# Attention tiles: the output projection and the norms of a tile moved into the key blocks of the next

### What does this kernel compute?

```python
def _L0_cond_ref(x, attn_bias, mask, g_in, null_attn_bias, null_kv, Wq, Wkv, Wo, g_out):
    xn = layernorm(x, g_in)
    q = (xn @ Wq).reshape(b, n, H, DH).transpose(0, 2, 1, 3) * scale
    k, v = split(xn @ Wkv)
    k = jnp.concatenate([nk, k], axis=1)      # nk, nv: one null key and value
    v = jnp.concatenate([nv, v], axis=1)
    sim = jnp.einsum('bhid,bjd->bhij', q, k) + bias
    sim = jnp.where(causal_mask, neg, sim)
    sim = jnp.where(mask_p[:, None, None, :], sim, neg)
    attn = jax.nn.softmax(sim, axis=-1)
    out = jnp.einsum('bhij,bjd->bhid', attn, v).transpose(0, 2, 1, 3).reshape(b, n, INNER)
    return layernorm(out @ Wo, g_out)

# next, in _L0_ffn_ref
rms = jnp.sqrt(jnp.mean(xf * xf, axis=-1, keepdims=True) + EPS)
xn = xf / rms * norm_weight
logits = xn @ router_weight.T + router_bias
```

### What was edited?

The projection of a finished tile leaves `after` and stands in each key block of the next tile, between the score products and the first turn; the norms leave `queries` and stand in each key block too, in two parts: `first_norm` ahead of DVE's wait for ALPHA, `second_norm` between the update of the sums and the adds of `pO`. ACT's two roots move along: one behind ALPHA, one behind the last `keep`. A tile with two key blocks makes projection and norms twice, with the same result. `turn_heads` now writes `pO`, the null scores go to `pT`. The unseen row has no product of its own: O is filled with nv and goes through `turn_heads` ahead of the first tile, then through the projection of the first key block. In `after`, the logits' turn is ahead of the head turn. The dead rows' transfer starts from a copy of the row, and ACT waits for it in the next tile's `rows_out`, where DVE waited for it before.

```diff
-            nv2 = sb("nv2", [P, 2, DH], into=ph)
-            nv2T = sb("nv2T", [P, P], into=ph)
...
             def keys_values_act(act):
                 act.wait_ge(att_in, 16 * ATT_LOADS)
-                act.activation(nv2[:], repeat(nv[:], 2), ACT.Copy).then_inc(nv2_ready, 1)
-                act.wait_ge(nv2_turned, 1)
-                act.activation(nv2T[:], pn[:, 0:P], ACT.Copy).then_inc(nv2_kept, 1)
                 act.wait_ge(moments, 8)
...
             def keys_values_pe(pe):
...
-                pe.transpose(pn[:, 0:P], nv2[:].rearrange("p a d -> p (a d)"), ident[:]).then_inc(nv2_turned, 1)
...
-                    ins = pe.matmul(pn[:, 0:D], nv2T[:], wo_sb[:, c], start=(c == 0), stop=(c == FC - 1))
...
                     def queries(b, qt, nq):
...
-                        pe.wait_ge(f_step, nq * FSTEP + 1)
                         for c in range(FC):
-                            ins = pe.matmul(pO[:, 0, 2 * c:2 * c + 2], qT[:, c], nk2[:], start=True, stop=True)
+                            ins = pe.matmul(pT[:, 0, 2 * c:2 * c + 2], qT[:, c], nk2[:], start=True, stop=True)
...
                     def keys(b, qt, kt, nq, nk):
...
+                        pe.wait_ge(k_done, done(nk * 2))
+                        project(nq)
...
                         def weigh(g):
+                            if g == 0:
+                                pe.wait_ge(f_step, nk * FSTEP + 1)
                             pe.wait_ge(pt_ready, nk * 4 + g + 1)
...
                     def after(b, qt, nq, nk):
                         pe.wait_ge(sc_ready, done(nk * 4 + 4))
-                        turn_row(nq)
+                        turn_row(nk)
+                        route(nq)
+                        turn_logits(nq)
                         turn_heads(nq + 1)
-                        route(nq)
-                        project(nq + 1)
-                        turn_logits(nq)
-
-                    tiles = pe.snap(live_tiles(pe, "pe_att", queries, keys, after))
-                    turn_row(tiles)
+
+                    turn_heads(0)
+                    blocks = pe.alloc_register("pe_blocks")
+                    tiles = pe.snap(live_tiles(pe, "pe_att", queries, keys, after, blocks))
+                    project(tiles)
+                    turn_row(done(pe.snap(blocks)))
...
+                    def rows_out(n):
+
                         with act.If(n < 1):
+                            act.activation(unseen[:], row[:], ACT.Copy).then_inc(dead_kept, 1)
+                            act.wait_ge(dead_kept, 1)
                             act.dma_start(table[0:B * N, 0:D].rearrange("(t p) d -> p t d", p=P),
+                                          repeat(unseen[:], T)).then_inc(dead_rows, 16)
+                        with act.If(n > 0):
+                            act.wait_ge(dead_rows, 16)
+                            act.dma_start(table[ds(act.snap(last) * P, P), 0:D], row[:]).then_inc(row_out, 16)
...
                     def queries(b, qt, nq):
-                        root(nq, 9)
                         act.wait_ge(q_proj, nq + 1)
...
-                        root(nq, 22)
-                        dead_rows_out(nq)
...
                         act.activation(st[:, ALPHA], st[:, DIF], ACT.Exp).then_inc(alpha_ready, 1)
+                        root(nk, 9)
                         keep(3)
+                        root(nk, 22)
+
+                    def heads_high(n):
+                        act.wait_ge(ot_done, n * 2 + 2)
+                        act.activation(OT[:, FC // 2:FC].rearrange("p c q -> p (c q)"), pO[:, 1], ACT.Copy).then_inc(ot_high, 1)
...
-                    dve.tensor_copy(pO[:, 0, 0:D], unseen[:]).then_inc(o_proj, 1)
+                    dve.wait_ge(att_in, 16 * ATT_LOADS)
+                    dve.tensor_copy(O[:], repeat(nv[:], H)).then_inc(o_ready, 1)
+                    turned(0)
...
                     def queries(b, qt, nq):
-                        dve.wait_ge(ot_done, nq * 2 + 2)
                         dve.memset(st[:, LEN], 1.0).then_inc(q_step, 1)
+                        dve.wait_ge(ot_done, nq * 2 + 2)
                         dve.tensor_copy(O[:], repeat(nv[:], H)).then_inc(q_step, 1)
-                        norms(nq, nq + 1)
...
                         put(17, dve.tensor_copy(st[:, MAX], st[:, TMAX]))
+                        first_norm(nk)
                         dve.wait_ge(alpha_ready, nk + 1)
                         put(18, dve.tensor_tensor(O[:], O[:], bcast(st[:, ALPHA], DH), ALU.mult))
                         put(19, dve.tensor_tensor(st[:, LEN], st[:, LEN], st[:, ALPHA], ALU.mult))
                         dve.wait_ge(k_step, done(at + 19))
                         put(20, dve.tensor_tensor(st[:, LEN], st[:, LEN], st[:, RS], ALU.add))
+                        second_norm(nk, nq)
...
-                        turned(nq + 1)
                         router(nq)
                         keep(nq)
-                        dve.wait_ge(dead_kept, 2)
-                        dve.wait_ge(dead_rows, 16)
+                        turned(nq + 1)
+                        dve.wait_ge(dead_kept, 3)
```

More of the change, by code:

```diff
@@ L230, in _, with live_tiles @@
                 dve.wait_ge(mask_step, 5)
-        def live_tiles(eng, name, on_tile, on_keys=None, after=None):
-            nq, nk = eng.alloc_register(name + "_nq"), eng.alloc_register(name + "_nk")
+        def live_tiles(eng, name, on_tile, on_keys=None, after=None, blocks=None):
+            nq, nk = eng.alloc_register(name + "_nq"), blocks or eng.alloc_register(name + "_nk")
             eng.reg_mov(nq, 0)
@@ L283, in moe_kernel @@
             pO = ps("pO", [P, 2, 512], ph)
-            pt, pk, pv, pn = [pS[:, n] for n in range(4)]
+            pt, pk, pv = [pS[:, n] for n in range(3)]
             (q_proj, q_ready, null_done, q_step, bias_in, staged, comb_ready, bias_ready, s_done, sc_ready, k_step, p_ready,
@@ L407, in _ @@
                     keys_values_sp(sp)
-                    sp.sem_inc(ot_done, 2)
-                    for s in (o_ready, ot_ready, ot_high):
-                        sp.sem_inc(s, 1)
+                    sp.sem_inc(row_out, 16)
                     sp.sem_inc(sc_ready, 5)
@@ L480, in _ @@
                     pe.wait_ge(wq_in, 16)
+                    pe.wait_ge(wo_in, 16)
                     def queries(b, qt, nq):
@@ L600, in keys @@
                         act.activation(st[:, ALPHA], st[:, DIF], ACT.Exp).then_inc(alpha_ready, 1)
+                        root(nk, 9)
                         keep(3)
+                        root(nk, 22)
+                    def heads_high(n):
+                        act.wait_ge(ot_done, n * 2 + 2)
+                        act.activation(OT[:, FC // 2:FC].rearrange("p c q -> p (c q)"), pO[:, 1], ACT.Copy).then_inc(ot_high, 1)
                     def after(b, qt, nq, nk):
                         columns(nq)
-                        act.wait_ge(ot_done, nq * 2 + 4)
-                        act.activation(OT[:, FC // 2:FC].rearrange("p c q -> p (c q)"), pT[:, 1], ACT.Copy).then_inc(ot_high, 1)
+                        heads_high(nq + 1)
+                        rows_out(nq)
                         dead_logits(nq)
-                        rows_out(nq, table[ds(act.snap(last) * P, P), 0:D], row[:])
                         act.reg_mov(last, b * QT + qt)
-                    tiles = act.snap(live_tiles(act, "act_att", queries, keys, after))
-                    root(tiles, 9)
-                    root(tiles, 22)
+                    heads_high(0)
+                    blocks = act.alloc_register("act_blocks")
+                    tiles = act.snap(live_tiles(act, "act_att", queries, keys, after, blocks))
+                    root(act.snap(blocks), 9)
+                    root(act.snap(blocks), 22)
                     columns(tiles)
-                    dead_rows_out(tiles)
+                    rows_out(tiles)
                     dead_logits(tiles)
-                    rows_out(tiles, table[ds(act.snap(last) * P, P), 0:D], row[:])
                     act.wait_ge(dead_rows, 16)
@@ L763, in after @@
                         dve.tensor_tensor(O[:], O[:], bcast(st[:, RL], DH), ALU.mult).then_inc(o_ready, 1)
-                        turned(nq + 1)
                         router(nq)
                         keep(nq)
-                        dve.wait_ge(dead_kept, 2)
-                        dve.wait_ge(dead_rows, 16)
+                        turned(nq + 1)
+                        dve.wait_ge(dead_kept, 3)
                         dve.reg_mov(last, b * QT + qt)
-                    tiles = dve.snap(live_tiles(dve, "dve_att", queries, keys, after))
-                    norms(tiles, tiles + 1)
+                    blocks = dve.alloc_register("dve_blocks")
+                    tiles = dve.snap(live_tiles(dve, "dve_att", queries, keys, after, blocks))
+                    first_norm(dve.snap(blocks))
+                    second_norm(dve.snap(blocks), tiles)
                     router(tiles)
```

(2 more changed lines are left out.)

48 lines of the change are left out of this document (17 added, 31 removed).

### Where does the old version spend its time?

The page is one execution under the profiler, slowest core; times in us unless marked ns, Lnnn a source line. Parts: engine busy times, 40 slices in busy tenths (PEclk is TensorE's granted clock), DMA queues, the critical chain, the costliest instruction groups (busy, mean ns, idle before and its releaser), DMA issues. The chain is left out here.

```text
span 882.5 us, 14235 instructions
## 1 busy us (share of the span) xinstructions
PE 694.8 (79%) x4385; PEld 636.3 (72%) x4386; DVE 474.9 (54%) x1023; ACT 336.0 (38%) x739; POOL 395.0 (45%) x515
## 2 busy tenths in 40 slices
PE   0777777511699999399989989978888989898991
PEld 0676667501699889387778867768778989898991
DVE  3353554478311111256877788866647855565760
ACT  1243445110133323124233332316746556475660
POOL 2222202000145445423554657636747665755873
PEclk9756675655799999769999999999999989898996
DMA  7870490040089994594000102006496463562222
GB/s 236 136 182 14 108 325 0 6 117 4 13 273 320 299 308 121 161 321 148 25 24 25 36 25 74 1 15 212 129 354 148 119 188 82 138 206 46 42 45 31
DMA packets 91760, 111.56 MB, mean 126 GB/s; under 512 B 9632, under 2 KB 80672, under 8 KB 91296
## 3 DMA queue, kind: packets, MB, share of 16 engines
q1 hardware_dynamic: 75072, 90.74, 33.4%
q0 software_dynamic: 11536, 14.30, 9.5%
q10 hardware_dynamic: 5072, 5.52, 1.9%
HBM read 93.84 MB, written 17.32 MB: 126 GB/s over the span
## 5 line engine op out<-in xcount | busy, mean ns | idle before, releaser
L1941 POOL DMA_INDIRECT out<-nyg,si x51 | 88.6, 1737 | 20.5 <-issue 20.2
L121 POOL TENSOR_TENSOR held<-ones 128x1 f32<-128x1 f32 x137 | 45.8, 334 | 116.2 <-ACT nyg L2034 53.8
L2042 ACT ACTIVATE nh<-npH,c_sb 128x288 f32<-128x288 f32 x128 | 62.1, 502 | 39.1 <-PE npH L2003 36.9
L1358 POOL DMA_INDIRECT nG<-ytab,gi x54 | 63.9, 1184 | 14.6 <-issue 13.0
L2081 DVE CAST nhh<-nh 128x576 fp32r<-128x576 f32 x64 | 33.0, 516 | 66.6 <-ACT nh L2042 66.6
L1851 DVE SCALAR_TENSOR_TENSOR xc<-pY,W,xc 128x264 f32<-128x264 f32 x160 | 67.3, 483 | 2.7 <-PE pY L1622 2.7
L1551 POOL TENSOR_TENSOR hidl<-sums,hidh 128x512 fp32r<-128x512 f32 x40 | 56.1, 1403 | 23.5 <-ACT hidh L1731 23.5
L1611 PE MATMUL pU<-xparts,gparts 128*128 128x512 f32 x240 | 65.5, 409 | 1.1 <-DVE xparts L1782 1.1
L1611 PE MATMUL pG<-xparts,gparts 128*128 128x512 f32 x240 | 64.1, 403 | 2.5 <-ACT sums L1711 2.5
L1786 DVE SCALAR_TENSOR_TENSOR sums<-sums 128x512 f32<-128x512 f32 x40 | 40.9, 1023 | 42.2 <-ACT sums L1711 41.7
L1104 PEld LDWEIGHTS mpH<-mXT,w_sb 128*128 128x128 f32 x512 | 61.2, 196 | 1.8 <-DVE mXT L1135 1.1
(11 more groups left out here) (412 smaller groups left out, 1891.8 us busy)
## 6 DMA issues: line engine op xcount, KB each, us to landing
w_sb<-in_w SPq DMA_DIRECT2D x32, 1024.0 KB, 8.3
w_sb<-in_v SPq DMA_DIRECT2D x30, 1024.0 KB, 9.8
bias_sb<-in_bias SPq DMA_DIRECT2D x4, 1024.0 KB, 14.2
gw<-in_wgate SPq DMA_DIRECT2D x17, 128.0 KB, 2.2
gw<-in_wup SPq DMA_DIRECT2D x17, 128.0 KB, 2.3
ytab<-xc SPq DMA_DIRECT2D x2, 1056.0 KB, 5.1
acc<-zrow SPq DMA_DIRECT2D x1, 2056.0 KB, 24.6
sums<-acc SPq DMA_DIRECT2D x4, 514.0 KB, 6.0
```

What stands on the lines that cost most here:

```text
L121: pool.tensor_tensor(held[:, n:n + 1], ones[:, 0:1], ones[:, 0:1], ALU.mult)
L1358: pool.indirect_dma_start(G[:, n], None, ytab, bass.IndirectOffsetOnAxis(ap=gi3[:, n:n + 1], axis=0)).then_inc(gathered, 16)
L1941: pool.indirect_dma_start(result, bass.IndirectOffsetOnAxis(ap=si3[:, n:n + 1], axis=0), yg[:, n], None, bounds_check=B * N - 1, oob_is_er ...
L2042: act.activation(h[:, c], pH[:, c % HBANKS, 0:WIDE], ACT.Gelu_apprx_tanh, bias=c1_sb[:, e, c:c + 1]).then_inc(gelu_done, 1)
```

### How long did it take before?

| | |
|---|---|
| median of three runs | 885.27 us (886.39, 885.27, 878.69) |
| the profiled execution's own time | 884.36 us |
| its span, first to last instruction | 882.5 us |
| PE busy, whole span | 694.8 us (79%) |
| DVE, ACT, POOL busy, whole span | 474.9, 336.0, 395.0 us |
| attention stage | 0 to 180 us of the span |
| in it: PE, DVE, ACT, POOL busy | 115.93, 76.08, 61.07, 32.01 us |
| in it: mean granted PE clock | 0.69 |

### Did it help?

New time over old: 0.9912, so faster.

The changed kernel took 876.05 us (median of 20 runs, 868.15 to 881.43) against 882.89 for the kernel before (20 runs): a ratio of 0.9912, 95% interval 0.9888 to 0.9937, or 7.8 us less (5.6 to 9.9). The ratio leaves out the runs in the slower state, so it is not the quotient of the two medians, which differ by 6.8. A second measurement gave 0.9907 (0.9873 to 0.9940). The forecast was 878, so 6.6 us less, in a range of 870 to 886.

The account below looks back on a forecast made before the run. The attention stage was taken as one chain hopping between engines, none full. Terms -1.6 + 10.3 + 3.5 - 5.3 - 1.2 + 0.9 = 6.6 off the profiled 884.36 gave 877.8, put at 878, range 870 to 886.

Parts of the forecast that it names:

- start: Before the first scores: unseen row's product removed, but table load behind the moments, colder PE and new head turn; loses 1.6.
- first boundary: First to second tile: last add to next scores takes 13.0 us instead of 23.4, a gain of 10.3.
- second boundary: Second to third tile: last add to next scores takes 13.0 us instead of 16.5, a gain of 3.5.
- tails and projection, four blocks: Key blocks: later norm ahead of the adds loses 5.3, projection beyond PE's hole loses 1.2.
- end: Stage's end: 1.43 gained from logits' turn and DVE's loop being ahead, 0.5 lost to that turn; +0.9.
- Tails: Block ends: adds wait for the second norm; -1.25 in blocks 1 and 4, -2.8 in block 2; -5.3 in all.
- a load 1.28 and a root 0.2, S + 14.6: First block: after ALPHA, table load and root put the root at S + 14.6, the finished row at S + 18.4.
- The third block was put at nothing: Third block's tail: no loss, since it ends by 141.5 and the next block's first DVE instruction waits until 142.25.
- Projection in the block: PE between scores and first turn: takes 4.0, 3.5, 4.3 and 3.5 us against a 3.13 hole plus 0.28 slack; -1.2.
- the signs of being wrong: Turns over 2 us late in each block, first block before 46, or anything behind the stage changing over 1 us.
- The clock stays up: Denser PE work keeps query products at 3.74, null scores 1.94, projection 3.3: 12.8 gained, 871.6 us; chance 0.28.
- Not covered: Projection runs at the lower clock in every key block, 3.2 us on ACT's path four times: 889.4; chance 0.12.
- The switch costs twice: ACT empties before each table load, about 1.28 more; root, norm and adds of blocks 1, 2, 4 later: 881.6; chance 0.10.

Follow-up runs that it names:

- the fifth experiment: Changed kernel with ACT's wait for the input tables moved behind its first square root, so the table load comes early: 871.53 us, ratio 0.9892.
- the ninth experiment: Changed kernel with early table load, POOL's bias additions held until the scaling of O, and six idle PE products at each tile's end: 867.62 us, ratio 0.9842.
- The fourth experiment: Kernel before with an unread PE product of the projection's size between scores and first turn in each key block: 875.65 us, ratio 0.9953.
- the seventh: Changed kernel with only the first of the projection's eight chunks: 101.24 us from first scores to last add, against 99.99.
- the first experiment: Changed kernel with the projection made twice in each key block, the first thrown away: 878.86 us, ratio 0.9958.
- the late roots alone: Kernel before with null scores in pT and ACT's roots behind the copies of qT, projection and norms left between tiles: 880.83 us, ratio 1.0010.

### Why was the prediction right, step by step?

The sum was to be 6.6; the profiles' means give 11.6, the timing 7.8 (5.6 to 9.9). That the time came within 2 us of 878 is in part luck: the stage gained nearly twice the sum, and the timing shows less of it than the profiles do. By terms:

| term | forecast | measured, means of two profiles each |
|---|---|---|
| start | -1.6 | -1.4 (scatter 3.4) |
| first boundary | +10.3 | +11.1 (23.25 to 12.18) |
| second boundary | +3.5 | +5.2 (16.90 to 11.74) |
| tails and projection, four blocks | -6.5 | -3.4 (-0.4, -1.35, +0.15, -1.8) |
| end | +0.9 | +0.1 |

The mechanism was right in most places, the sizes in fewer. *Start*: the load stood where the order put it, and the fifth experiment took it off the path; its 1.28 held. The -1.6 as a whole is neither confirmed nor refuted: in the execution that the forecast was read from S lay at 46.42, and at 46.49 in the first one after.

*Boundaries*: projection and norm left, and what stayed is the chain that the forecast listed; it is 12.2 and 11.7 instead of 13.0, since the null scores took 1.95 for 2.6, the query products 4.48 and 4.23 for 4.9, and the logits' turn ahead of the heads some 0.3 for 0.6 (67.92 to 68.24), less the 0.8 that the scaling of O lost to POOL, which I did not foresee.

*Tails*: the term most mis-sized, together with the projection -3.4 for -6.5. The last add is indeed the end of the norm's chain (3.7 from reciprocal to row, as forecast), but ALPHA comes earlier than before, at S + 12.3 for S + 12.8, because the scores at the upper level take 2.79 for 3.79. The step that put the root's load alone onto the path ("a load 1.28 and a root 0.2, S + 14.6") was incomplete: in the first block the root is ready at 60.53, and DVE's scaling of O and the two sums behind it end at 60.57, so that taking the load away would give nothing there. The third block was put at nothing, and there the load costs PE 1.00 us of waiting ahead of the fourth block's scores; the +0.15 hides it, since PE's work in the block runs faster than before.

*Projection in the block*: 4.61, 4.17, 4.08 and 3.72 against 4.0, 3.5, 4.3 and 3.5; longer in three of the four, yet the keep waited 0.31 us, once.

*End*: the last projection took 6.51 where I took the old 5.72; the ninth experiment shows that it is PE's level there (3.69).

Of the signs that the prediction named, the next scores 12.2 us after the last add, the norm chain in front of that add and the projection in its hole came as said. The stage's end (167.34 and 166.63 for 173 to 174) and the first scores (46.49 and 45.76 for 48) did not, the last keep waited 1.3 us for the load where no wait was expected, and two of the signs of being wrong appeared: scores before 46, and a rest of the program that differs by more than 1 us (704.56 for 702.34). Those two lie within what two executions of the kernel before differ by (3.4 and 3.1 us), so they could not decide.

The rivals. *The clock stays up*, with 871.6, is in part what happened: 12.8 in the stage was its sum, 11.6 was measured, PE's mean granted clock in the stage went from 0.69 to 0.83. But of its three terms only the null scores ran as it had them (1.95); the query products took 4.2 to 4.7 for 3.74 and the projections 3.7 to 4.6 for 3.3. The fourth experiment (3.7 us) and the ninth (5.2) bear its mechanism out; the seventh (1.25) does not decide. I gave it 0.28 and should have given it more: the rows at the second boundary spoke for it. *Not covered* is refuted (0.31 us), but the first experiment shows its price beyond the hole. *The switch costs twice* is refuted: ALPHA ends at 59.02 and the load starts at 59.04; the load ends at 60.32 and the root starts at 60.33. The Trainium skill, ScalarE: Activation LUTs, section "What ACT_TABLE_LOAD costs", adds some 1380 ns of drain to every switch; the trace shows none beside the load. The timed gain lies nearer to the forecast than the profiled one; the 3 us between them go with the two executions of before, which were longer than their medians, and are otherwise open.

### What carries over to other kernels?

Between stages of a chain, move a dependent step into a hole that a later stage has anyway, and count the whole boundary: the late roots alone gave nothing, the wait only went from ACT to DVE. Price PE work in a hole with what it does for the work behind it; idle products at places where PE waits were worth 3.7 and 5.2 us of the stage here, in one profile each; the timing confirms the first (0.5%) and cannot tell the second. Before an engine is made earlier, look at who starts on its signal and which of its neighbours' operations that will meet.

### What did the runs show of the hardware?

A DVE TENSOR_TENSOR with both inputs in SBUF, on a single column, took 1.12 to 1.23 us beside POOL's 128x512 additions and 0.15 without them. The same head turn took 1.91 us behind a waiting PE (granted 0.50 in 65 to 70 us, that is 1.2 GHz) and 1.04 behind idle products (1.00 in 65 to 70, 2.4 GHz). A table load of 1.28 us cost nothing where DVE's scaling of O ran beside it (first block), and 1.00 us where the last keep, and PE behind it, waited for it (third block). Adding PE work made the kernel before faster by 0.5% (0.1 to 0.9).
